# Identity products in four places of an eight-core kernel: both orthogonalisations, the query mixture and the last mixture

**Trace summary.** One profiled execution on the slowest core, in us unless ns is written; L12 is line 12 of the kernel. 1 busy time (PEld: TensorE's weight loads), 2 busy tenths in 40 slices (PEclk: granted clock), 3 DMA queues, 4 the chain that ended last, 5 costly groups with the idle time before them and its releaser, 6 DMA issues. The chain is left out here.

```text
span 381.3 us, 6568 instructions; the slowest of 8 cores (379.0 to 381.3 us)
## 1 busy us (share of the span) xinstructions
PE 345.5 (91%) x2073; PEld 278.1 (73%) x2073; DVE 258.9 (68%) x651; ACT 225.5 (59%) x520; POOL 202.7 (53%) x216
## 2 busy tenths in 40 slices
PE   7998899999998797799999999989699589999965
PEld 7876678888886685488888888877686356777754
DVE  4797896778767545688777785544356847778625
ACT  2679676656855365677657585546523448767512
POOL 2434677777786101458777789258743403334302
PEclk9999999999999999999999999999896789999986
DMA  6100000000000000000000000066000000000000
GB/s 183 33 0 1 2 0 2 2 0 3 0 2 0 3 1 0 2 0 2 1 2 2 0 2 1 2 175 165 2 0 3 0 1 0 2 3 2 2 1 14
DMA packets 6986, 5.81 MB, mean 15 GB/s; under 512 B 1060, under 2 KB 6438, under 8 KB 6824
## 3 DMA queue, kind: packets, MB, share of 16 engines
q1 hardware_dynamic: 6948, 5.39, 5.3%
q10 hardware_dynamic: 4, 0.00, 0.0%
HBM read 5.26 MB, written 0.13 MB: 14 GB/s over the span
## 5 line engine op out<-in xcount | busy, mean ns | idle before, releaser
L1051 POOL TENSOR_TENSOR g_dgl<-g_dg,g_dgh 128x512 fp32r<-128x512 f32 x28 | 36.3, 1297 | 21.5 <-ACT g_dgh L1119 21.5
L1051 POOL TENSOR_TENSOR g_hl<-work,g_hh 128x512 fp32r<-128x512 f32 x32 | 41.4, 1295 | 6.9 <-ACT g_hh L1132 6.9
L1051 POOL TENSOR_TENSOR g_dul<-g_du,g_duh 128x512 fp32r<-128x512 f32 x32 | 42.0, 1311 | 2.9 <-ACT g_duh L1113 2.9
L1099 ACT ACTIVATE work<-g_G 128x512 f32<-128x512 f32 x32 | 19.2, 599 | 39.7 <-PE g_G L67 39.6
L1840 POOL TENSOR_SCALAR t_pr<-t_pr,t_rinv 128x512 f32<-128x512 f32 (+1 forms) x32 | 18.3, 588 | 31.2 <-DVE t_rinv L2018 31.2
L1336 DVE TENSOR_TENSOR g_hTl<-g_H,g_hTh 128x512 fp32r<-128x512 f32 x32 | 22.1, 690 | 17.3 <-ACT g_hTh L1126 17.2
L1315 DVE SCALAR_TENSOR_TENSOR work<-work,g_G 128x512 f32<-128x512 f32 x32 | 21.8, 681 | 14.2 <-ACT work L1099 9.4
L1119 ACT ACTIVATE g_dgh<-g_dg 128x512 fp32r<-128x512 f32 x32 | 20.3, 634 | 7.5 <-DVE g_dg L1366 7.5
L1366 DVE TENSOR_TENSOR g_dg<-g_B,g_w 128x512 f32<-128x512 f32 x32 | 21.8, 682 | 4.2 <-PE g_B L67 4.2
L1324 DVE SCALAR_TENSOR_TENSOR work<-g_U,work 128x512 f32<-128x512 f32 x32 | 21.8, 682 | 2.2 <-POOL g_hl L1051 2.1
L1126 ACT ACTIVATE g_hTh<-g_H 128x512 fp32r<-128x512 f32 x32 | 19.4, 606 | 5.6 <-PE g_H L1217 5.6
(11 more groups left out here) (375 smaller groups left out, 1089.4 us busy)
## 6 DMA issues: line engine op xcount, KB each, us to landing
raw_wqkv<-in_w_qkv SPq DMA_DIRECT2D x1, 1536.0 KB, 9.6
x<-in_x SPq DMA_DIRECT2D x4, 256.0 KB, 4.9
raw_we<-in_We SPq DMA_DIRECT2D x1, 512.0 KB, 4.1
wout<-in_w_out SPq DMA_DIRECT2D x1, 512.0 KB, 11.5
mask<-in_mask SPq DMA_DIRECT2D x1, 384.0 KB, 10.4
gv<-in_ttt_gate SPq DMA_DIRECT2D x1, 256.0 KB, 6.1
gv<-in_ttt_val SPq DMA_DIRECT2D x1, 256.0 KB, 6.3
proj<-in_ttt_proj SPq DMA_DIRECT2D x1, 256.0 KB, 6.6
```

The lines of the kernel that those rows point to most:

```text
L1051: pool.tensor_tensor(dst, src, high.bitcast(F32), ALU.subtract).then_inc(made, 1)
```

**Starting point.**

| | us |
|---|---|
| time, median of 3 (lowest to highest) | 382.98 (382.96 to 383.10) |
| the profiled execution | 383.03 |
| span of its slowest core, core 4 | 381.3 |
| spans of the eight cores | 379.0 to 381.3 |
| busy on core 4: TensorE, VectorE, ScalarE, GpSimd | 345.5, 258.9, 225.5, 202.7 |
| mean granted TensorE clock, cores 0 to 7 | 0.967, 0.971, 0.975, 0.974, 0.966, 0.971, 0.970, 0.966 |

**Reference program.**

```python
# layer 1: test-time training of gate, val, proj, two steps
for _ in range(2):
    grads = jax.grad(loss_fn)(theta)
    theta = {kk: theta[kk] - LR * newton_schulz(grads[kk]) for kk in theta}   # 5 iterations each
h_q = swish(q @ gate) * (q @ val)
x = x + h_q @ proj @ proj_w + proj_b
x = x + ffn(layernorm(x))          # top-2 mixture of 8 experts
x = x + attention(layernorm(x))    # 16 heads, block-causal mask
x = x + ffn(layernorm(x))          # the same mixture again

def newton_schulz(G):              # X = G / norm
    for _ in range(5):
        A = X @ X.T
        X = a * X + (b * A + c * (A @ A)) @ X
```

**Modification.**

`keep_warm`, which was in the kernel, multiplies the identity with itself into a bank. It is now called at the end of each orthogonalisation (6 products in the first, 12 in the second), four times in the query mixture (4, 4, 10, 8) and twice in the last mixture (10, 5). Each target is a bank, or a quarter of one, that holds nothing yet to be read. Two waits on `x` in front of two of the groups order the writes.

```diff
@@ schulz_phase, pe: after the last products
+            keep_warm(pe, ident[:, :], side[:, 3, :], 6 if again else 12)
@@ query_mixture_phase, pe
+            def idle(bank, count):
+                keep_warm(pe, k.ident[:, :], banks[:, bank, 0:P], count)
+
             gate_up(1, 2)
             gate_up(1, 3)
             output(2)
+            idle(6, 4)
             R.turn(pe, 0)
             output(3)
 
             biases(0)
             biases(1)
             R.logits(pe, 0)
             X.multiply(pe, 0, 0)
+            pe.wait_ge(q["x"], 1)
+            idle(4, 4)
             R.turn(pe, 1)
             X.multiply(pe, 0, 1)
             R.logits(pe, 1)
...
             biases(3)
             experts(3)
 
+            pe.wait_ge(X.s["x"], OWN)
+            idle(1, 10)
             T.turn(pe, 0, turned[0])
+            idle(1, 8)
             pe.wait_ge(T.s["xl"], 1)
@@ last_mixture_phase, pe
                 for half in range(2):
                     X.bias(pe, t, half)
+            keep_warm(pe, k.ident[:, :], banks[:, 5, 0:P], 10)
             R.turn(pe, 0)
+            keep_warm(pe, k.ident[:, :], banks[:, 5, 0:P], 5)
             R.logits(pe, 0)
```

**Estimate beforehand.** The slowest core, core 6, was taken to set the time: -0.7 + 0.85 - 1.2 - 0.3 = -1.35 us; with 0.3 us of core 4's lead, 383.0 gives about 381.2 us, 379.3 to 383.0 in 8 of 10 cases.

**Outcome.** New time over old: 0.9977, so close to no change.

The changed kernel took 382.2 us (median of 17) beside 383.03 us for the kernel before in the same session; the ratio is 0.9977, 95% interval 0.9971 to 0.9984. That is 0.9 us faster (383.03 x 0.0023), where 1.8 us was forecast. An execution in which the cores of one die show a lower clock and much longer spans (one of the 17, 409.99 us) is left out of every comparison.

The account below looks back on a forecast made before the run.

Parts of the forecast that it names:

- the lead of the core that was slowest before: Core 4 against core 6: core 4 gains more but leads by 0.6 us before; half of that, 0.3 us, comes on top.
- the late start: Start of the query layer: twelve products end some 0.6 us after VectorE's last instruction at 269.04, delaying the switch.
- the query layer and mixture: Core 6, first query matmul to attention: about 1.3 us regained at the start, +0.85 in the mixture, -1.2 at the end.
- The clock is low in three stretches on every core: TensorE, every core: half clock behind idle waits or sparse work; products pay only if clock stays up and groups fit gaps.
- The third stretch: Last mixture: transpose and logits at full clock save 0.9 us; with the products' delay, net -0.3 us.
- The second orthogonalisation: Its end: twelve matmuls and the fold regain about 1.3 us, products end some 0.6 us late; net -0.7 us.
- The six products of the first orthogonalisation: End of the first orthogonalisation: the six products fit their gap and change little.
- Four products in front of a transpose in the query mixture: Query mixture: x, second norm and VectorE's chain come 0.85 us later; cores 0, 3, 4 regain about 2.5 us; slowest core +0.85.
- End of the query layer, -1.2 us: Ten products fit the 3.45 us wait, eight end about 0.1 us late; value products' spacing halves; second norm limits gain to -1.2.
- Last mixture, net -0.3 us: Ten products end 0.5 us after normalised x, five 0.1 us late; transpose and logits save 0.9 us; net -0.3.
- its way to slower: Strongest way to slower: clock falls anyway, products behind it take twice as long, time near 384.5 us; chance of slower 0.12.

**Why the prediction was half right.**

The kernel became 0.9 us faster (ratio 0.9977, 0.9971 to 0.9984), where 1.8 us was forecast. **The main cause of the measured outcome:** the products hold TensorE's clock at 1.00 from the second orthogonalisation to attention on all eight cores, which takes 1.7 us off the query layer (median 36.8 to 35.07 us, and up to 3.6 us on the core that set the time before), but the twelve products in front of that layer start it 0.96 us late, and the groups of the last mixture lengthen that stage by 0.2 us, and by 1.9 us (16.2 us and not 14.3) on the core that set the time.

The forecast was a sum for core 6, -1.35 us, plus 0.3 us for the lead of the core that was slowest before; its terms add up to 381.35 us and were written down as 381.2. On core 6 the stages moved by -0.35 us: 0.97 for the late start (0.6 was forecast), -1.52 for the query layer and mixture (-1.65), +0.20 for the last mixture (-0.3). That the time still fell by 0.9 us comes from the cores with the longest query layer: on core 4, the slowest before, it went from 38.65 to 35.06 us.

- *The clock is low in three stretches on every core, each behind a wait or sparse work, and the products bring it back.* Right for the first two: the granted clock reads 1.00 in every window between 262 and 314 us, where it read 0.50 to 0.97 in several. With the products at the end of the query layer taken out (and those of the last mixture too) the kernel took 383.12 us, as much as before, against 381.4 us with them. The third stretch was judged wrongly, see below.
- *The second orthogonalisation: 1.3 us regained, 0.6 us of delay, net -0.7.* The regained part was 1.45 us (the layer took 36.5 us with the clock low at its start and 35.07 us with it up). The delay was mis-sized: the twelve products took 2.84 us (267.18 to 270.02 us on core 4) and not 2.6, and began 0.1 us later than the sum has them, so they end 0.96 us and not 0.6 us after VectorE, and the query layer starts 1.46 us behind them. Net -0.5. Seven products fitted, kept the clock up and started the layer 6.02 us after the first `acc` matmul again (6.98 with twelve).
- *The six products of the first orthogonalisation fit and change little.* The second gradient starts 5.53 us after the first `acc` matmul in both kernels. In the profile before, core 7's clock fell there (0.50 from 153.7 to 160.5 us) and it took 113.46 us from the start of that gradient to the next `acc` matmul, against 112.08 us on cores 0 and 6; after the change it fell there on no core. It fell there on 2 of the 16 cores profiled without the six and on none of the 48 profiled with them. The six were not tried alone.
- *Four products in front of a transpose in the query mixture cost 0.85 us on a core that keeps its clock.* About right, and a little low: without both groups of four, the four cores that kept the clock took 1.03 us less. The saving where the clock falls was smaller than the 2.5 us that was forecast for some cores: 1.0 to 2.0 us of stretch, so at least what the groups cost and at most 1 us more. Without them (and without those of the last mixture) the kernel took 380.75 us, against 381.4 us with them, a difference inside the intervals.
- *End of the query layer, -1.2 us.* About right: without the ten and eight the layer took 0.8 to 1.4 us longer. Two cores then also carried the low clock into attention, which took 58.8 us and not 57.8, as one core did in the kernel before. The prediction had no term for that.
- *Last mixture, net -0.3 us: ten products end 0.5 us after the normalised x, and transpose and logits at full clock return 0.9 us.* **This step failed**, and most of the missing gain lies here. On a core at full clock the ten products end 1.0 us after the normalised x (0.5 was forecast), so the transpose comes 0.97 us late and logits 0.67 us late; the mixture takes 14.5 us and not 14.3: +0.2 us. So the full clock returned about 0.8 us, and the delay of 0.97 us took more than that. (With these products alone taken out it takes 14.5 us on most cores too, so on a core that is not hit they bring nothing.) Where the clock falls just in front of the products they take 4.13 us and not 2.50, and the mixture takes 16.2 us: +1.9 us. The prediction had named exactly this ("the clock falls all the same, the products behind it take twice as long") as its way to slower, for all cores at once; it happens on some cores, and the time is that of the slowest. With the products of the last mixture taken out the kernel took 381.4 us (ratio 0.9961, 0.9948 to 0.9974) against 382.2 us (0.9977, 0.9971 to 0.9984) with them, and the slowest core's span fell by 0.8 us while the median core's moved by 0.1.

How often a core is hit is seen in one profile (one core of eight) and otherwise only in spans and mean clocks. The mean clock alone does not tell: in that profile core 6 had 0.994 too, from a fall at 125.8 us, and ended at 379.5 us, where the core that was hit in the last mixture ended at 380.9 us and the six others at 378.5 to 378.9 us. In all 16 executions compared the slowest core's mean clock was 0.993 or 0.994, and in 15 of them its span was 380.1 to 380.9 us. That fits a fall in front of the last mixture in nearly every execution; it was not traced each time. Open as well is why the time moved by more or less than the stages of the profiled cores did: without the twelve products it rose 1.2 us by the medians where the stages say 0.5 us, and with seven in their place it fell 0.45 us where they say 0.96 us. A likely reason, not shown: the falls hit other cores in each execution, and a stage that varies between cores moves the slowest one by another amount than its median.

The Trainium skill, "TensorE: Matmul & The Clock Gate", section "What's actually happening", says that the engine has two clock states, 1.2 and 2.4 GHz, with the lower as the default that activity lifts, and that the moment of the switch differs from run to run of one kernel. The traces mostly agree: stretches that lie clear of a switch read 0.50 or 1.00, and the same ten products ran on seven cores at 1.00 and on the eighth at 0.50 from 366.1 us on. The exception is one execution of the kernel without the groups of four, where two cores read 0.81 for 15 us.

**What to carry to other kernels.**

Filler for an idle engine is paid by its end, not by its sum: take its length at the lower clock too, and let it end before what the engine waits for is there, since all that stands behind it in the stream starts late otherwise (0.97 us here). Fill first the wait that is followed by work that TensorE sets itself (here the value products, 1.4 to 1.7 us of time); in front of a short chain with other engines in it (transpose, logits) a full clock returned less than the filler took. On several cores judge a term by the slowest core: a loss that hits one core in eight counts in full once the other stages are even, and hardly at all while they are not.

**What the runs showed of the hardware.**

- The clock fell on core 3 at 366.1 us although TensorE's only idle time in the 3 us before it was 0.69 us at the phase change; what ran around that were matmuls of 33 rows and short output products. In the query mixture without the fours it fell on four cores between 288.9 and 291.2 us, on core 0 with TensorE busy 1.76 of the 2.00 us around it. In neither place did a long idle wait stand in front of the fall, as it does at the start of the query layer (3.17 us without the twelve).
- Ahead of all the products the clock of one to three cores fell at about 126 us for 3.4 us in seven of the eight profiles. After the change it was core 6's, and its first `acc` matmul came at 147.58 us, against 146.4 to 147.1 us on the others.
- In one execution the granted clock of cores 0 and 1 was 0.81 from 181 to 196 us, while cores 2 and 3 of the same die stayed at 1.00; the spans of cores 0 and 1 were 382.7 and 381.0 us, against 377.7 to 378.8 us on the others.
- Ten 128x128 float32 identity products held TensorE for 2.33 us at full clock (from 365.05 us to the transpose at 367.38) and for 3.97 us where the clock fell 0.3 us into them (365.78 to 369.75), 0.23 and 0.40 us each.
- Where the clock was low for 6.8 us from about 366 us on, the last mixture without products took 14.4 to 14.6 us, with its logits 4.06 to 4.08 us after its start. On the core where it fell only behind the logits, for 3.4 us, it took 13.45 us with logits at 3.82 us. At full clock with the delay of 0.97 us it took 14.5 us. So the clock there is worth 0.8 to 1 us, about as much as the delay.
